# Taking up two expert results per token block: one two-row load and a VectorE addition instead of a load and an accumulating transfer

## The chip, the core and the metric

The kernel runs on one core of a Trainium2 chip. The core has a matrix engine (TensorE, in the profile PE, its weight loads PEld), VectorE (DVE), ScalarE (ACT), GpSimd (POOL) and SyncE (SP), and 16 DMA engines that work off the transfers which SyncE and GpSimd issue. SBUF is the memory on the chip with 128 partitions; PSUM receives what TensorE computes, in eight banks; DRAM is outside. The metric is device time in microseconds (us), the median of several executions.

## The reference

A graph network with mixture-of-experts layers over 3125 nodes (tokens) and 103125 directed edges. Cut to what matters:

```python
h = relu(layernorm(x)) @ W_in + b_in                     # 3125 x 256
for l in range(3):
    agg = segment_sum(h[src], dst) / deg                 # mean over neighbours
    logits = concat([h, agg]) @ router_W[l] + router_b[l]
    vals, idx = top_k(logits, 2); gates = softmax(vals)  # 2 of 8 experts
    # 4 weak experts: relu(agg @ W + b); 4 strong: relu(agg @ W1 + b1) @ W2 + b2
    moe = sum over the two chosen experts of gate * expert(agg)
    h = h + sigmoid(h @ conf_W[l] + conf_b[l]) * moe
return x + h @ W_out + b_out                             # 3125 x 128
```

## The kernel before

The tokens are cut into NB = 25 blocks of 128 (the last has 53). A first part builds the adjacency as a dense matrix in DRAM (`at_scratch`, 800 KB for a block of destinations). Then come three layers, each with the same phases:

- Phase A: for each block the mean over neighbours, as matrix products with the adjacency block, then routing. GpSimd scatters each token's row twice to the slots of its two experts.
- Phase B: each expert takes its slots in units of 256 rows. The results, already times gate and confidence, are scattered by GpSimd to the DRAM tensor `results` (`token_results` in the profile). It has for each layer l and each choice k (0 or 1) the 3125 rows of 256 float32 numbers. After the last real unit GpSimd also issues scatters of padding units.
- Phase C (layers 0 and 1): for each block b the new h is h + result 0 + result 1. After the third layer this is done in the last stage of the program (the block `c3`), with the output projection.

Phase C by engine. SyncE (`fetch_block`, the DMA at L979) waits on the semaphore `combined` until the buffer `y_got[:, v]`, v = b % 4, is free, and loads result 0 of the block, 128 KB. GpSimd (`add_results`, L988) waits for this load (`got[v]`) and issues a second transfer, 128 KB too, that adds result 1 onto the buffer while it writes (`accum_op=ALU.add`), and counts on `summed[v]`. VectorE (`combine`) adds the two parts of h (h is kept as a high and a low part) into `h_new` (L998), computes in phase C the low part of the block before (`lower`, L1715, passed in as `between`), drains, waits for `summed[v]` and adds `y_got` to `h_new` (L1003). L1715 waits ahead for ScalarE's high part. A wait by `hold` is two things: the wait (L109) and a count on the semaphore `held`; where the value to wait for depends on a loop's counter, register arithmetic stands ahead (L108). TensorE then transposes the new block (L142) and, one block behind, computes its share of the router's logits (L149); ScalarE copies the high part (L1507), the transposed block (L131) and the logits (L135). `h_new` has two buffers, and L998 waits until the block before the last is transposed.

The order in SyncE's queue at the start of phase C: the loads of blocks 0 to 3; then a wait until all scatters of phase B, padding too, have landed (`every_quad_sent`); then two loads of the adjacency for the next layer (`load_first`, L1200, 800 KB each); then the loads of blocks 4 to 24, each waiting for `combined`. GpSimd's queue has phase B's scatters (L1357) and then the accumulating transfers. On VectorE blocks 1 to 20 are a loop of four blocks a turn, the last four are written out. A join of all engines ends phase C; phase A of the next layer follows (L1551 and L1553, with a drain between, compute its mean).

The last stage: SyncE loads x, the weights and the bias of the output, then results with the same `fetch_block`; VectorE first adds the output's bias to x in 25 additions (L1929), then per block runs `combine` (no `between`) and, one block behind, adds TensorE's product to x (`finish`, L1935). TensorE transposes (L142) and multiplies by W_out (L1962); ScalarE copies the transposed block (L1919). In phases A and B the memory under `y_got` serves as `x_rows` and `agg_out`; in the last stage `y_got` is a tensor of its own.

Of the kernel before, what the change touches and what calls it, by code (L numbers as in the profile page):

```python
# [25 lines left out]
F32 = mybir.dt.float32  # L26
# [6 lines left out]
ALU = mybir.AluOpType  # L33
AX = mybir.AxisListType

P = 128
# [3 lines left out]
def gnn_program(nc, x, edges, dst, w_in, b_in, route_w, route_b, pieces, weak_b, b1, b2, w_out, b_out, out):  # L40
    N, IN = x.shape
    E = edges.shape[0]
    LAYERS, _, KR, NE1 = route_w.shape
# [5 lines left out]
    H = KH * P  # L49
# [29 lines left out]
    with ExitStack() as ctx:  # L79
        def sb(name, shape, dt, c=ctx):  # L80
            return c.enter_context(nc.sbuf_tensor(name, list(shape), dt))

        def sem(name):
            return ctx.enter_context(nc.semaphore(name))
# [22 lines left out]
        def hold(eng, s, value):  # L107
            eng.wait_ge(s, value)  # L108
            eng.sem_inc(held, 1)  # L109
# [839 lines left out]
        GOT = 4  # L949
        assert (NB - 1) % GOT == 0  # L950
        got = [sem(f"got{i}") for i in range(GOT)]
        summed = [sem(f"summed{i}") for i in range(GOT)]
        GFIRST, GOTHER = (NB - 1) // GOT + 1, (NB - 1) // GOT
        FIRST, SECOND = TRIPS + 1, TRIPS
        SC = 5
# [7 lines left out]
        def blocks_in_turn(eng, step):  # L963

            with eng.Fori(0, (NB - 1) // GOT) as i:
                for v in range(GOT):
                    step(GOT * i + v, v, i, P)
            step(NB - 1, 0, (NB - 1) // GOT, LROWS)

        def got_count(l, v, i):  # L970
            return 16 * ((GOTHER if v else GFIRST) * l + i + 1)

        def result_rows(l, k, b, rows):
            at = results[0:LAYERS * 2 * N, :].rearrange("(l k n) f -> l k n f", l=LAYERS, k=2)
            return at[bass.ds(l, 1), k, bass.ds(b * P, rows), :].rearrange("o p f -> p (o f)")

        def fetch_block(sp, y_got, l, b, v, rows):
            hold(sp, combined, NB * l + b + 1)
            sp.dma_start(y_got[0:rows, v], result_rows(l, 0, b, rows)).then_inc(got[v], 16)  # L979

        def fetch_results(sp, y_got, l):
            blocks_in_turn(sp, lambda b, v, i, rows: fetch_block(sp, y_got, l, b, v, rows))

        def add_results(pool, y_got, l):

            def both(b, v, i, rows):
                hold(pool, got[v], got_count(l, v, i))
                nc.gpsimd.dma_start(y_got[0:rows, v], result_rows(l, 1, b, rows), accum_op=ALU.add  # L988
                                    ).then_inc(summed[v], 16)
            blocks_in_turn(pool, both)  # L990

        def combine(dve, y_got, l, b, v, i, rows=P, between=None):

            n = NB * (l + 1) + b
            R = slice(0, rows)
            hold(dve, hT_done, n + 1)
            hi, lo = (t[R, bass.ds(b, 1)].rearrange("p o f -> p (o f)") for t in (h_hi, h_lo))
            nc.vector.tensor_tensor(h_new[R, v % 2], hi, lo, ALU.add)  # L998
            if between is not None:
                between()  # L1000
            dve.drain()
            hold(dve, summed[v], got_count(l, v, i))
            nc.vector.tensor_tensor(h_new[R, v % 2], h_new[R, v % 2], y_got[R, v], ALU.add).then_inc(new_ready, 1)  # L1003
            return dve.drain()

        def in_pairs(eng, step):
# [6 lines left out]
        with ExitStack() as c2:  # L1013
# [19 lines left out]
            v = pool_f[:, H:H + 2 * TOK].rearrange("p (u n) -> p u n", u=2)  # L1033
            agg_out = pool_f[:, 3 * H:3 * H + AGG * 2 * WIDE].rearrange("p (u k f) -> p u k f", u=AGG, k=2)
            x_rows = pool_f[:, 3 * H:3 * H + RING * 2 * WIDE].rearrange("p (u s f) -> p u s f", u=RING, s=2)
            y_got = pool_f[:, 3 * H:3 * H + GOT * H].rearrange("p (u f) -> p u f", u=GOT)

            stage_f = sb2("stage", [P, 4 * H], F32)
            stage = stage_f[:].rearrange("p (u f) -> p u f", u=2)
# [128 lines left out]
            def layers(phase_a, phase_b, phase_c, eng):  # L1168
                with eng.Fori(0, LAYERS - 1) as l:
                    phase_a(l)  # L1170
                    phase_b(l, False)
                    phase_c(l)
                    join(eng, l + 1)
                phase_a(LAYERS - 1)
                phase_b(LAYERS - 1, True)
# [121 lines left out]
            @block.gpsimd  # L1297
            def _(pool):
                pool.sem_inc(agg_free, AGG)
                nc.gpsimd.memset(pool_f[:], 0.0)  # L1300
                for t in (sums[0], sums[1], before_f):
                    nc.gpsimd.memset(t[:], 0.0)
                nc.gpsimd.iota(unit_no[:], pattern=[[1, UNITS + 3]], base=0, channel_multiplier=0,
                               allow_small_or_imprecise_dtypes=True)
                nc.gpsimd.iota(token_no[:], pattern=[[P, NB], [N, 2]], base=0, channel_multiplier=1,
                               allow_small_or_imprecise_dtypes=True)
                pool.drain()
                pool.sem_inc(y_free, 2)
                for p in range(2):
                    pool.sem_inc(x_in[p], 1)  # L1310
                for q in range(YRING):
                    nc.gpsimd.dma_start(results[LAYERS * 2 * N:LAYERS * 2 * N + P, :], agg_hi).then_inc(y_out[q], 16)
                    pool.wait_ge(y_out[q], 16)
                pool.sem_inc(zeroed, 1)

                def phase_a(l):
                    nc.gpsimd.dma_start(bias[:, 0:NWEAK, :], weak_b[bass.ds(l, 1)].to_broadcast([P, NWEAK, H])
                                        ).then_inc(small_in, 16)
                    nc.gpsimd.dma_start(bias[:, NWEAK:NE, :], b2[bass.ds(l, 1)].to_broadcast([P, NSTRONG, H])
                                        ).then_inc(small_in, 16)  # L1320
                    nc.gpsimd.dma_start(b1_sb[:], b1[bass.ds(l, 1)].rearrange("o p u -> p (o u)")).then_inc(small_in, 16)

                    def scatter(b, v):
                        n = NB * l + b
                        hold(pool, slot_ready, n + 1)
                        for k in range(2):
                            if k == 1:
                                hold(pool, twin_ready, n + 1)
                            nc.gpsimd.indirect_dma_start(  # L1329
                                out=slot_x[:], out_offset=bass.IndirectOffsetOnAxis(ap=slot_now[:, v % 2, k:k + 1], axis=0),  # L1330
                                in_=agg_out[:, v, k], in_offset=None,
                                bounds_check=XROWS - 1, oob_is_err=False).then_inc(scattered, 16)
                        hold(pool, scattered, 32 * (n + 1))
                        pool.sem_inc(agg_free, 1)

                    pool.wait_ge(s_cleared, 2 * TRIPS * 16)
                    scatter(0, 0)
                    with pool.Fori(0, (NB - 1) // AGG) as i:
                        for k in range(AGG):
                            scatter(AGG * i + 1 + k, (1 + k) % AGG)  # L1340

                def phase_b(l, last):
                    units, _, _, quads_before = before_layer(pool)
                    total, _ = pairs_of(pool, counts_of(pool, l), 0)
                    quads = quads_of(pool, total)
                    def landed(q, quads_so_far):

                        hold(pool, y_out[q], 32 * quads_so_far + 16)
                        pool.sem_inc(y_free, 1)

                    with pool.Fori(0, quads) as i:
                        for q in range(YRING):
                            U = YRING * i + q
                            landed((q + 2) % YRING, quads_before + i + q // 2)
                            for s in range(2):
                                hold(pool, y_final, 2 * (units + 3 * l + U) + s + 9)
                                nc.gpsimd.indirect_dma_start(  # L1357
                                    out=results[:], out_offset=bass.IndirectOffsetOnAxis(ap=dest[:, q, s:s + 1], axis=0),
                                    in_=y_sb[:, q, s], in_offset=None, bounds_check=LAYERS * 2 * N - 1, oob_is_err=False
                                    ).then_inc(y_out[q], 16)  # L1360
                    landed(2, quads_before + quads)

                layers(phase_a, phase_b, lambda l: add_results(pool, y_got, l), pool)

            @block.scalar
            def _(act):
# [505 lines left out]
        with ExitStack() as c3:  # L1872
            L = LAYERS - 1
            x_all = sb("x_out", [P, NB, OUT], F32, c3)
            y_got = sb("y_got", [P, GOT, H], F32, c3)
            w_out_sb = sb("w_out_sb", [P, KH, OUT], F32, c3)
            b_out_sb = sb("b_out_sb", [P, OUT], F32, c3)
            o_in = sem("o_in")
# [8 lines left out]
            def _(sp):  # L1887
# [16 lines left out]
                sp.wait_ge(o_ready, NB + 2)  # L1904
                sp.dma_start(out[(NB - 1) * P:N, :], x_all[0:LROWS, NB - 1]).then_inc(o_stored, 16)
                sp.wait_ge(o_stored, 16 * ((NB - 1) // GROUP + 1))

            @block.gpsimd
            def _(pool):
                add_results(pool, y_got, L)  # L1910

            @block.scalar
            def _(act):
# [93 lines left out]
```

## Time and profile before

| | |
|---|---|
| median of 3 executions | 1618.55 us (1617.05 to 1620.61) |
| the profiled execution: its time | 1615.73 us |
| its span from first to last instruction | 1614.1 us |
| TensorE's mean granted clock | 0.884 of full speed |
| busy: PE, PEld | 1286.1 us (80%), 1001.4 us (62%) |
| busy: DVE, ACT, POOL | 952.6 us (59%), 953.2 us (59%), 573.0 us (35%) |
| transfers | 222.96 MB, mean 138 GB/s |

Busy shares are means over stages that are bound by different things. For a change within one stage the rows of that stage count: what an engine waited for there, and how its instructions lie in time. All start times are microseconds from the start of the profiled span.

### The profile page before, as it was taken

The numbers are of one execution on the slowest core, as the hardware profiler recorded it, in microseconds if no ns is written. First come the engines' busy times: TensorE is split into PE (matmuls) and PEld (weight loads), VectorE is DVE, ScalarE is ACT, GpSimd is POOL, SyncE is SP. The second block draws the span as 40 slices with busy tenths as digits, with TensorE's granted clock in tenths as the row PEclk, the third lists the DMA queues.
The fourth block names the chain that finished last, engine by engine and source line by source line (L and its number), as shares of the span: only waits on it lengthen the run. The fifth ranks groups of instructions, "written<-read, shape, count | busy, mean of one in ns | idle before, by whom it ended". The sixth has DMA issues, their size and how long they took to land. (4 is left out here: it accounts for less than half of the span.)

```text
span 1614.1 us, 43478 instructions
## 1 busy us (share of the span) xinstructions
PE 1286.1 (80%) x7809; PEld 1001.4 (62%) x7809; DVE 952.6 (59%) x3966; ACT 953.2 (59%) x2177; POOL 573.0 (35%) x684
## 2 busy tenths in 40 slices
PE   4898999976999668965699995695579996679636
PEld 4644444435777458964577774595567775579524
DVE  7798999962666555544366655553536666455334
ACT  3677777764666367853466654674456663567501
POOL 5366455002222243233122233624312322442322
PEclk8899999997999889985699997998569998899855
DMA  2055576564655243226456533523745662442265
GB/s 71 6 153 156 158 198 196 168 210 161 201 200 202 85 140 88 86 62 147 121 168 202 202 125 115 157 66 94 141 127 189 209 203 83 138 117 77 59 136 107
DMA packets 142379, 222.96 MB, mean 138 GB/s; under 512 B 32391, under 2 KB 110239, under 8 KB 142280
## 3 DMA queue, kind: packets, MB, share of 16 engines
q1 hardware_dynamic: 110872, 167.02, 35.0%
q0 software_dynamic: 31408, 54.84, 12.2%
q8 instruction: 35, 0.57, 0.1%
q14 instruction: 64, 0.52, 0.1%
HBM read 130.48 MB, written 96.12 MB: 140 GB/s over the span
## 5 line engine op out<-in xcount | busy, mean ns | idle before, releaser
L1774 PE MATMUL bank<-h_parts,shared 128*128 128x512 f32 x1875 | 491.3, 410 | 28.1 <-ACT shared L1385 28.0
L1774 PEld LDWEIGHTS bank<-h_parts,shared 128*128 128x128 f32 x1875 | 341.6, 191 | 95.5 <-issue 28.6
L1357 POOL DMA_INDIRECT token_results<-at_in_sb,dest x192 | 188.0, 979 | 287.4 <-ACT at_in_sb L1463 254.7
L1329 POOL DMA_INDIRECT slot_inputs<-phase_buffer,slot_now x150 | 147.3, 982 | 386.5 <-DVEq L1607 270.0
L1385 ACT ACTIVATE shared<-at_in_sb 128x640 fp32r<-128x640 f16 x375 | 242.6, 725 | 12.6 <-issue 6.3
L618 DVE TENSOR_SCALAR oh_m<-iota_m,key_m 128x400 f16<-128x400 f16 x980 | 234.7, 317 | 1.6 <-issue 1.1
L716 PE MATMUL bank<-oh_m,oh_s 128*128 128x400 f16 x980 | 198.4, 333 | 22.5 <-DVE oh_m L618 10.5
L716 PEld LDWEIGHTS bank<-oh_m,oh_s 128*128 128x128 f16 x980 | 85.2, 97 | 114.4 <-issue 67.2
L142 PE MATMUL bank<-identf,h_new 128*128 128x128 f32 x200 | 62.4, 412 | 111.8 <-DVE h_new L1003 111.4
L493 ACT ACTIVATE oh_s<-bank 128x512 f16<-128x512 f32 x250 | 143.9, 597 | 0.9 <-PE bank L730 0.5
L480 ACT ACTIVATE piece<-bank 128x400 f16<-128x400 f32 x196 | 99.3, 506 | 66.1 <-PE bank L716 52.3
L1801 PE MATMUL bank<-identf,hT 128*128 128x128 f32 x360 | 67.1, 289 | 85.7 <-ACT hT L1455 84.5
L1399 ACT ACTIVATE phase_buffer<-bank 128x256 f32<-128x256 f32 x75 | 28.9, 386 | 177.3 <-PE bank L1746 177.3
L436 POOL DMA_DIRECT2D ed<-in_edges x96 | 114.1, 1193 | 40.9 <-issue 40.9
L1843 PE MATMUL bank<-w_hi,shared 128*128 128x256 f32 x608 | 117.8, 291 | 1.9
L1825 PE MATMUL bank<-shared,w_hi 128*128 128x256 f32 x608 | 112.2, 287 | 6.7 <-DVE shared L1664 6.7
L142 PEld LDWEIGHTS bank<-identf,h_new 128*128 128x128 f32 x200 | 33.4, 202 | 122.8 <-DVE h_new L1003 117.1
L1687 DVE TENSOR_TENSOR shared<-phase_buffer,shared 128x256 fp32r<-128x256 f32 x152 | 64.7, 426 | 76.0 <-ACT shared L1482 76.0
L1463 ACT ACTIVATE at_in_sb<-at_in_sb,phase_buffer x174 | 82.9, 504 | 40.2 <-DVE at_in_sb L1669 36.7
L1664 DVE TENSOR_TENSOR shared<-bank,shared 128x256 fp32r<-128x256 f32 x180 | 72.9, 423 | 54.4 <-ACT shared L1448 49.8
L1455 ACT ACTIVATE hT<-phase_buffer 128x512 f32 (+1 forms) x93 | 58.7, 631 | 72.6 <-DMA phase_buffer<-slot_inputs 37.4
L1801 PEld LDWEIGHTS bank<-identf,hT 128*128 128x128 f32 x360 | 41.1, 146 | 95.6 <-issue 95.5
(199 smaller groups left out, 2469.2 us busy)
## 6 DMA issues: line engine op xcount, KB each, us to landing
at_in_sb<-at_scratch SPq DMA_DIRECT2D x75, 800.0 KB, 4.8
slot_inputs<-fill SPq DMA_DIRECT2D x24, 1161.0 KB, 8.5
phase_buffer<-slot_inputs SPq DMA_DIRECT2D x96, 258.0 KB, 2.9
at_scratch<-piece SPq DMA_DIRECT2D x25, 800.0 KB, 3.8
stage<-in_pieces SPq DMA_DIRECT2D x60, 256.0 KB
phase_buffer<-token_results SPq DMA_DIRECT2D x48, 128.0 KB, 2.5
phase_buffer<-token_results POOLq DMA_DIRECT2D x48, 128.0 KB, 3.5
token_results<-at_in_sb,dest POOLq DMA_INDIRECT x192
```

The source lines that it names most:

```text
L436: pool.dma_start(ed[:, par, g * CH:(g + 1) * CH, :], edges[bass.ds(first, CAP), :].rearrange("(p k) two -> p k two", k=CH)).then_inc(ed_in ...
L480: nc.scalar.activation(piece[:, slot, :, (gi % GP) * WIN:(gi % GP + 1) * WIN], bank[gi % 4][:, 0:MW].rearrange("p (s d) -> p s d", d=WIN), ...
L493: nc.scalar.activation(oh_s[:, half, GRP * g:GRP * (g + 1)].rearrange("p c n -> p (c n)"), bank[6 + g % 2][:], ACT.Relu).then_inc(hot_s_re ...
L618: last = nc.vector.tensor_scalar(oh_m[:, gi % HOTS, c], iota_m[:], key_m[:, par, s:s + 1], None, ALU.is_equal)
L716: last = nc.tensor.matmul(bank[gi % 4][:, 0:MW], oh_s[:, half, gi * CH + c], oh_m[:, gi % HOTS, c], start=(c == 0), stop=(c == CH - 1))
L1329: nc.gpsimd.indirect_dma_start(out=slot_x[:], out_offset=bass.IndirectOffsetOnAxis(ap=slot_now[:, v % 2, k:k + 1], axis=0), in_=agg_out[:, ...
L1357: nc.gpsimd.indirect_dma_start(out=results[:], out_offset=bass.IndirectOffsetOnAxis(ap=dest[:, q, s:s + 1], axis=0), in_=y_sb[:, q, s], in ...
L1385: last = nc.scalar.activation(at_r[:, u].rearrange("p s d -> p (s d)")[:, cols], at[:, cols], ACT.Copy)
L1774: last = nc.tensor.matmul(bank[u][:, 0:2 * H], at_r[:, slot, s, :], h_parts[:, s].rearrange("p k f -> p (k f)"), start=(a + s == 0), stop= ...
L1801: last = nc.tensor.transpose(bank[x_bank[s]][:, k * P:(k + 1) * P], x_now[:, s, k * P:(k + 1) * P], identf[:])
L1825: last = nc.tensor.matmul(bank[unit_bank[f]][:, 0:TOK], w[:, NWEAK + KH * (e - NWEAK) + k, f * P:(f + 1) * P], a[:, k].rearrange("p s n -> ...
L1843: last = nc.tensor.matmul(bank[3 + s][:, 0:H], a[:, f, s * P:(s + 1) * P], w[:, q, cols], start=(f + j == 0), stop=(f == KF - 1 and j == 2))
```

## The change

The source view of `result_rows` now spans both choices, so that one load of SyncE brings both results of a block side by side, 256 KB with two rows of 1 KB for each token. `y_got` has room for both (in phase C it lies over more of the memory that phase B uses, still within the same tensor). GpSimd's transfers, `add_results` and the semaphores `summed` are gone. `combine` waits for the load, adds result 1 to result 0 on VectorE behind `between` and ahead of the drain, and then adds the sum to `h_new` as before. The last stage has no GpSimd part any more.

```diff
-        summed = [sem(f"summed{i}") for i in range(GOT)]
...
-        def result_rows(l, k, b, rows):
+        def result_rows(l, b, rows):
+
             at = results[0:LAYERS * 2 * N, :].rearrange("(l k n) f -> l k n f", l=LAYERS, k=2)
-            return at[bass.ds(l, 1), k, bass.ds(b * P, rows), :].rearrange("o p f -> p (o f)")
+            return at[bass.ds(l, 1), :, bass.ds(b * P, rows), :].rearrange("o k p f -> p (o k) f")
...
-            sp.dma_start(y_got[0:rows, v], result_rows(l, 0, b, rows)).then_inc(got[v], 16)
+            sp.dma_start(y_got[0:rows, v], result_rows(l, b, rows)).then_inc(got[v], 16)
...
-        def add_results(pool, y_got, l):
-
-            def both(b, v, i, rows):
-                hold(pool, got[v], got_count(l, v, i))
-                nc.gpsimd.dma_start(y_got[0:rows, v], result_rows(l, 1, b, rows), accum_op=ALU.add
-                                    ).then_inc(summed[v], 16)
-            blocks_in_turn(pool, both)
...
             if between is not None:
                 between()
+            hold(dve, got[v], got_count(l, v, i))
+            nc.vector.tensor_tensor(y_got[R, v, 0], y_got[R, v, 0], y_got[R, v, 1], ALU.add)
             dve.drain()
-            hold(dve, summed[v], got_count(l, v, i))
-            nc.vector.tensor_tensor(h_new[R, v % 2], h_new[R, v % 2], y_got[R, v], ALU.add).then_inc(new_ready, 1)
+            nc.vector.tensor_tensor(h_new[R, v % 2], h_new[R, v % 2], y_got[R, v, 0], ALU.add).then_inc(new_ready, 1)
             return dve.drain()
...
-            y_got = pool_f[:, 3 * H:3 * H + GOT * H].rearrange("p (u f) -> p u f", u=GOT)
+            y_got = pool_f[:, 3 * H:3 * H + GOT * 2 * H].rearrange("p (u k f) -> p u k f", u=GOT, k=2)
...
-                layers(phase_a, phase_b, lambda l: add_results(pool, y_got, l), pool)
+                layers(phase_a, phase_b, lambda l: None, pool)
...
-            y_got = sb("y_got", [P, GOT, H], F32, c3)
+            y_got = sb("y_got", [P, GOT, 2, H], F32, c3)
...
-            @block.gpsimd
-            def _(pool):
-                add_results(pool, y_got, L)
```

## Rows read from the trace of the kernel before

**Rows 1.** Waits, whole span: engine line waited for: us in total, times, longest

```profile
DVE h_new L1003 <- DMA phase_buffer<-token_results: 39.1, 15, 15.3
```

**Rows 2.** Timeline, start of phase C, layers 0 and 1: start, us, instruction [idle before]

```profile
720.30 2.38 SPq L979 DMA_DIRECT2D phase_buffer<-token_results  x4
...
726.32 3.73 POOL L988 DMA_DIRECT2D phase_buffer<-token_results  x4 [0.89 <-issue]
...
726.90 0.93 SPq L1200 DMA_DIRECT2D at_in_sb<-at_scratch  x2
...
732.41 0.42 DVE L1003 TENSOR_TENSOR h_new<-h_new,phase_buffer 128x256 f32<-128x256 f32 x1 [15.29 <-DMA phase_buffer<-token_results]
...
1125.85 0.93 SPq L1200 DMA_DIRECT2D at_in_sb<-at_scratch  x2
```

**Rows 3.** Windows: length, busy us of each engine, PEclk, DMA share, GB/s

```profile
721.20:724.20 3.00, 0.00 (x0) 0.00 (x0) 0.00 (x0) 0.00 (x0) 2.23 (x3) 0.50 0.61 175
728.90:734.10 5.20, 0.69 (x2) 0.29 (x2) 1.03 (x3) 0.79 (x2) 1.14 (x2) 0.50 1.04 332
```

**Rows 4.** Line 1003, both phases C and blocks 4 to 20: duration, first and last start

```profile
L1003 DVE TENSOR_TENSOR h_new<-h_new,phase_buffer x50: 416/426/427, 732.4 to 1182.8; 128x256 f32<-128x256 f32 x48, 53x256 f32<-53x256 f32 x2
...
L1003 DVE TENSOR_TENSOR h_new<-h_new,phase_buffer x17: 426/426/426, 741.2 to 774.9; 128x256 f32<-128x256 f32 x17
...
L1003 DVE TENSOR_TENSOR h_new<-h_new,phase_buffer x17: 424/426/427, 1139.9 to 1173.6; 128x256 f32<-128x256 f32 x17
```

**Rows 5.** Timeline of VectorE, blocks 7 and 8 of layer 0's phase C

```profile
747.09 0.42 DVE L1715 TENSOR_TENSOR h_parts<-h_new,h_parts 128x256 f32 x1
747.69 0.43 DVE L1003 TENSOR_TENSOR h_new<-h_new,phase_buffer 128x256 f32<-128x256 f32 x1 [0.19 <-issue]
748.64 0.43 DVE L998 TENSOR_TENSOR h_new<-h_parts 128x256 f32 x1 [0.52 <-issue]
748.98 0.42 DVE L1715 TENSOR_TENSOR h_parts<-h_new,h_parts 128x256 f32 x1
749.75 0.43 DVE L1003 TENSOR_TENSOR h_new<-h_new,phase_buffer 128x256 f32<-128x256 f32 x1 [0.35 <-DMA phase_buffer<-token_results]
```

**Rows 6.** Line 108 on VectorE's sequencer, 749.4 to 749.7: ns, start

```profile
L108 DVEq FUSED_REGOPS  x1: 129/129/129, 749.5 to 749.5; - x1
```

**Rows 7.** Timeline, last three blocks of layer 0's phase C

```profile
780.45 0.43 DVE L1003 TENSOR_TENSOR h_new<-h_new,phase_buffer 128x256 f32<-128x256 f32 x1 [1.93 <-DMA phase_buffer<-token_results]
...
782.25 0.43 DVE L1003 TENSOR_TENSOR h_new<-h_new,phase_buffer 128x256 f32<-128x256 f32 x1 [0.19 <-issue]
...
784.35 0.42 DVE L1003 TENSOR_TENSOR h_new<-h_new,phase_buffer 53x256 f32<-53x256 f32 x1 [0.32 <-DMA phase_buffer<-token_results]
```

**Rows 8.** Timeline of the last stage: its start and two blocks

```profile
1545.28 5.13 DVE L1929 TENSOR_TENSOR x_out<-x_out,b_out_sb 128x128 f32<-128x128 f32 x25 [24.38 <-DMA b_out_sb<-in_b_out]
...
1576.94 0.42 DVE L1003 TENSOR_TENSOR h_new<-h_new,y_got 128x256 f32<-128x256 f32 x1 [0.19 <-issue]
...
1577.79 0.64 PE L142 MATMUL bank<-identf,h_new 128*128 128x128 f32 x2
...
1578.91 0.43 DVE L998 TENSOR_TENSOR h_new<-h_parts 128x256 f32 x1 [0.37 <-issue]
...
1579.62 0.43 DVE L1003 TENSOR_TENSOR h_new<-h_new,y_got 128x256 f32<-128x256 f32 x1 [0.29 <-issue]
...
1580.14 0.65 PE L142 MATMUL bank<-identf,h_new 128*128 128x128 f32 x2
```

**Rows 9.** DMA issues, page: tensors, queue, count, KB each, median us to landing

```profile
phase_buffer<-slot_inputs SPq DMA_DIRECT2D x96, 258.0 KB, 2.9
...
phase_buffer<-token_results POOLq DMA_DIRECT2D x48, 128.0 KB, 3.5
```

**Rows 10.** Timeline, phase A of layer 1: two operations with a drain between

```profile
803.16 0.48 DVE L1551 TENSOR_SCALAR phase_buffer<-bank,rdeg 128x256 f32<-128x256 f32 x1 [9.06 <-PE bank L1774]
803.74 0.48 DVE L1553 SCALAR_TENSOR_TENSOR phase_buffer<-bank,rdeg,phase_buffer 128x256 f32<-128x256 f32 x1
```

## The prediction, made before the result was known

> **What bounds the kernel now.** The change touches only the stages in which every block of 128 tokens takes up its two expert results: phase C of layers 0 and 1 (25 blocks each) and the last stage (25 blocks). The rest of the span, some nine tenths, runs as before, so I read the trace of these stages alone and ask at each point which wait ends last.
>
> First the table of waits [rows 1]: over all blocks VectorE's final addition (L1003) waits for the accumulating transfer only 15 times, 39.1 us in sum. Most transfers are hidden behind the ring of four buffers, and the question is where those 15 waits lie.
>
> Then the order of events at the start of layer 0's phase C [rows 2]. SyncE issues the first four loads of results at 720.30. GpSimd's queue has the last scatters of phase B ahead, so its four accumulating transfers come only at 726.32, at 0.9 us each. SyncE issues two loads of the adjacency for the next layer, 800 KB each, at 726.90. The first final addition starts at 732.41, after 15.29 us of waiting, and 6.1 us after the transfer that it needs was issued, where the median lands in 3.5 [rows 9]. The windows say why [rows 3]: the first loads moved at 175 GB/s between 721.2 and 724.2, but from 728.9 to 734.1 the DMA engines are full, at 332 GB/s, with the adjacency and the accumulating transfers together. In layer 1 the adjacency is issued at 1125.85 [rows 2].
>
> Then the steady part [rows 4]: block 4 to block 20 take 33.7 us in both layers, 2.11 us a block. In a plain block [rows 5] L1715 starts 0.60 us ahead of L1003 (0.42 us of work, a gap of 0.19); 0.95 us after the start of L1003 comes L998 of the next block, and 0.34 us later L1715. L998 lasts 0.43, so L1715, which has a wait and a count ahead of it but no drain, starts before L998 has ended. The idle time there has no releaser but "issue": it is VectorE's own drains and sequencer. In this part VectorE's chain sets the pace. Two blocks in four have 0.35 ahead of L1003 in place of 0.19 [rows 5]: the sequencer works out the value that it waits for, 0.129 us at 749.5, behind the drain [rows 6].
>
> In the last blocks of the phase, which run faster, transfers come late again: 1.93 us idle ahead of the addition at 780.45, where the next has 0.19 [rows 7].
>
> In the last stage TensorE sets the pace [rows 8]: transposes start at 1577.79 and 1580.14, 2.35 us apart, though the additions they need start 2.68 apart. The first addition ends at 1577.36, 0.43 us ahead of its transpose, the second at 1580.05, 0.09 ahead. If a transpose needs 0.05 of this, three blocks in four have 0.38 us to spare and the one behind the loop's branch 0.04.
>
> **The change part by part.** It removes 75 accumulating transfers and GpSimd from the chain: VectorE waits for SyncE's load itself. It doubles that load to 256 KB. It adds 75 additions of 128x256 on VectorE, behind L1715 and ahead of the drain, with the wait (and the arithmetic for it) in front of them. Queued behind this wait are L1003 and the next block's additions, as behind the old one.
>
> *Start of phase C.* The load for block 0 is issued at 720.30 as before; the nearest row for its size, 258 KB, lands in 2.9 us [rows 9], so at 723.2. At 175 GB/s [rows 3] each further load takes 1.5 us, less than a block. The new addition and its drain take about 0.55, so L1003 of block 0 starts at 723.8, 8.6 us earlier. Four blocks of 2.2 us would bring block 4 to 732.6. But its load is behind the adjacency in SyncE's queue, and that stays at 726.90, since SyncE waits there for GpSimd's scatters. Full flow begins 2 us after that issue [rows 3]; the 1.6 MB, less 0.1 MB of the ramp, take 4.5 us at 332 GB/s, and block 4's 256 KB 0.8 us (at 332) to 1.5 (at 175). It lands at about 734.6 and its L1003 starts at 735.2, 8.3 us after the adjacency's issue. Before it was 741.2 [rows 4]: 6.0 us gained. In layer 1, 1125.85 + 8.3 = 1134.15 against 1139.9: 5.75. Together 11.75 us. Bounds: nothing holds block 4 (732.6, 2.6 us more for each layer); or it lands 2 us later.
>
> *The steady blocks.* The new addition follows L1715 as L1715 follows L998: it starts 0.34 us behind and takes 0.43. Behind it stands a drain without a wait or a count. The nearest rows with only a drain between are L1551 and L1553: 803.16 + 0.48 to 803.74, 0.10 us [rows 10]. L1715 to L1003 takes 0.34 + 0.43 + 0.10 = 0.87 us where it took 0.60: 0.27 more in the two plain blocks. In the two others it took 0.77 [rows 5]; the arithmetic now lies ahead of the drain, under L1715's run, so 0.10 more. The mean is 0.18; for 16 blocks in each of two layers 5.8 us lost. Bounds for a block: 0.08 (a still smaller gap), and 0.43 + 0.19 = 0.62 (nothing overlaps and the gap stays). I take the lower part since L998 and L1715 show an overlap with a wait between two additions.
>
> A rule speaks against the change here. The row: L998 runs 0.43 us and L1715 starts 0.34 us after it [rows 5]. The Trainium skill, page "VectorE: DVE Perf Modes", section "The DRAIN you can't avoid", says that the next operation does not start until the pipeline has emptied, that semaphores between operations cost nothing extra, and that operations are to be saved rather than semaphores; an operation that is not held starts earlier. The row agrees on the semaphore and shows the earlier start. Read strictly, 0.43 in place of 0.34, the rule would make the loss of the steady blocks 8.7 us in place of 5.8.
>
> *The last blocks of phase C.* The idle time of 1.93 falls to 0.19 [rows 7]: 1.7 us; in layer 1, whose four blocks take 9.2 us against 9.4 (block 20 by [rows 4], the last L1003 by [rows 4, 7]), 1.5. The cost is 8 x 0.27 = 2.1. Net 1.1 gained.
>
> *The last stage.* VectorE's 25 additions of the bias hold its start until 1545.28 + 5.13 [rows 8]; the first loads of results, 1 MB, flow meanwhile (3.2 us at 332 GB/s), so nothing is gained. L998 to L1003 takes 0.71 [rows 8] and then 0.34 + 0.43 + 0.10 = 0.87: 0.16 us later. That fits the 0.38 to spare for three blocks in four; for the fourth 0.12 pass on, 6 times, with 0.2 for the first block and as much for plain blocks with a smaller gap: 1.2 us lost. Bounds: nothing, and 0.62 - 0.38 = 0.24 for each of 25 blocks plus the 1.2, about 7.
>
> *The rest.* GpSimd's issues vanish, but nobody waited for them outside the waits above. Phase A's start is held by the join behind the last block and moves with it.
>
> Sum: - 11.75 + 5.8 - 1.1 + 1.2 = - 5.85 us. The profiled execution took 1615.73 us (span 1614.1), 2.8 less than the median of 1618.55; the sum gives 1609.9 for it and 1612.7 for the median.
>
> **Rivals.** They differ mostly in d, the cost of the new addition per block of phase C. Against gains of 11.75 + 3.2 = 14.95 us stand 40 d, 1.2 in the last stage, and from d = 0.38 on 25 (d - 0.38) more.
>
> *A, the forecast:* d about 0.2 over all 40 blocks (0.08 to 0.25): 3.7 to 10.5 us faster. Chance 0.56.
>
> *B, no measurable change:* additions don't overlap here, or the arithmetic isn't hidden, d 0.26 to 0.41. With 0.43 in place of 0.34 d is 0.27 and the time 1618.55 - 14.95 + 10.8 + 1.2 = 1615.6; with the whole gap too about 0.36, and 1619.2. For it: the 0.19 may belong to the drain alone. Against: rows 5, where L1715 starts early behind a wait. Chance 0.24. The first of these times is what the skill's section named above would give, read strictly.
>
> *C, slower:* the place is VectorE's chain in a steady block; from d = 0.41 on the change loses over 0.2%, and at 0.62, with nothing overlapping, the time is 1618.55 - 14.95 + 24.8 + 1.2 + 6.0 = 1635.6. For it: VectorE sets the pace of 50 blocks and gets more work there. Against: the overlap in rows 5. Chance 0.14.
>
> *D, faster still:* block 4's load isn't held behind the adjacency. Then 5.2 us more, 1607.5. For it: nothing in the rows shows two transfers of SyncE in strict order. Against: even a transfer from GpSimd's own queue came late while the adjacency flowed. Chance 0.06.
>
> **How the numbers follow.** A change of under 0.2% (3.2 us) can't be told from none. Faster holds A and D: 0.62. Same is B, 0.24, slower C, 0.14. The time is A's, 1612.7, and A's own range 1608 to 1615. For 8 in 10 the range reaches from D's time through B, 1607.5 to 1620; most of C lies beyond.
>
> **What would show it.** The first L1003 of phase C some 3.5 us after the first load's issue, not 12. A stall of 2 to 3 us ahead of block 4 in both layers. Blocks 4 to 20 in 36.6 us, not 33.7. The new addition 0.34 us behind L1715 and L1003 0.53 behind it. No wait for DMA after block 4. The last stage's beat at 2.35 to 2.4. The prediction is wrong if L1003 comes later than 0.6 behind the new addition, if the stall ahead of block 4 is over 5 us, or if the transposes of the last stage wait for L1003 in every block.

## The result and the profile after

The changed kernel takes 1605.56 us (median of 4, 1602.85 to 1605.94) against 1618.78 for the kernel before in the same comparison: ratio 0.9915, 95% interval 0.9897 to 0.9932, 13.2 us faster. The prediction had 1612.7 with a range of 1607.5 to 1620: the direction was right, the size less than half of what came, and the time lies outside the range.

The profiled execution took 1605.94 us, 9.8 less than the one of before, with a span of 1604.3. I cut both traces at the same events. Lengths of the stretches in us:

| stretch | before | after | difference | predicted |
|---|---|---|---|---|
| layer 0: first load of results to L1003/L996 of block 4 | 20.9 | 14.5 | -6.4 | -6.0 |
| layer 1: the same | 20.2 | 14.3 | -5.9 | -5.75 |
| blocks 4 to 20, both layers | 67.4 | 71.7 | +4.3 | +5.8 |
| blocks 20 to 24, both layers | 18.6 | 16.5 | -2.2 | -1.1 |
| block 24 to the first copy of the next phase A, both | 14.8 | 10.3 | -4.5 | 0 |
| last stage: first bias addition to the end | 68.8 | 69.5 | +0.7 | +1.2 |
| sum | | | -13.9 | -5.85 |

The remaining stretches, where nothing was changed, are together 4.1 us longer in this one execution. They vary by several us from one execution to the next: SyncE's first load of phase C starts anywhere from 716.8 to 725.6 us in the thirteen profiled executions of this study, though no edit touches what runs ahead of it. The record has a hint: of the 19 executions of the kernel before that go with runs 1 to 4, the shortest, 1612.55 us, has a mean granted TensorE clock of 0.889 and the longest, 1625.79 us, of 0.878. That the clock makes the difference was not shown. The stretches that were changed repeat to some tenths of a us (run 9).

The start of layer 0's phase C after the change, the timeline in the same columns as [rows 2]; L994 is the new addition, L996 the final one (L1003 before), L1193 the adjacency:

```profile
721.99 2.52 SPq L979 DMA_DIRECT2D phase_buffer<-token_results  x4
...
724.85 0.43 DVE L994 TENSOR_TENSOR phase_buffer<-phase_buffer 128x256 f32<-128x256 f32 x1 [6.03 <-DMA phase_buffer<-token_results]
725.35 0.42 DVE L996 TENSOR_TENSOR h_new<-h_new,phase_buffer 128x256 f32<-128x256 f32 x1
...
728.61 0.95 SPq L1193 DMA_DIRECT2D at_in_sb<-at_scratch  x2
...
736.00 0.42 DVE L994 TENSOR_TENSOR phase_buffer<-phase_buffer 128x256 f32<-128x256 f32 x1 [2.38 <-DMA phase_buffer<-token_results]
736.49 0.43 DVE L996 TENSOR_TENSOR h_new<-h_new,phase_buffer 128x256 f32<-128x256 f32 x1
```

The first block's data is there 2.9 us after the issue, the final addition 3.4 us after it instead of 12.1. Block 4 waits 2.38 us and comes 7.9 us behind the adjacency's issue (predicted 8.3). The table of waits has only four waits of the new addition for a load in both phases together, against the 15 of [rows 1] (us in total, times, longest):

```profile
DVE phase_buffer L994 <- DMA phase_buffer<-token_results: 17.1, 4, 6.5
```

A steady block, VectorE's timeline, against [rows 5]:

```profile
740.09 0.43 DVE L990 TENSOR_TENSOR h_new<-h_parts 128x256 f32 x1 [0.53 <-issue]
740.43 0.42 DVE L1708 TENSOR_TENSOR h_parts<-h_new,h_parts 128x256 f32 x1
740.76 0.42 DVE L994 TENSOR_TENSOR phase_buffer<-phase_buffer 128x256 f32<-128x256 f32 x1
741.26 0.43 DVE L996 TENSOR_TENSOR h_new<-h_new,phase_buffer 128x256 f32<-128x256 f32 x1
742.20 0.43 DVE L990 TENSOR_TENSOR h_new<-h_parts 128x256 f32 x1 [0.52 <-issue]
```

The new addition starts 0.33 us behind L1708, before that has ended, with a wait between; L996 starts 0.50 behind it. The block is 2.11 us long, 0.21 more than a plain block before. Over blocks 4 to 20, line 996 by windows, as [rows 4]:

```profile
L996 DVE TENSOR_TENSOR h_new<-h_new,phase_buffer x17: 424/426/427, 736.5 to 772.4; 128x256 f32<-128x256 f32 x17
...
L996 DVE TENSOR_TENSOR h_new<-h_new,phase_buffer x17: 424/426/427, 1128.7 to 1164.6; 128x256 f32<-128x256 f32 x17
```

35.9 us in place of 33.7: 0.14 us a block, where the forecast had 0.18. The plain blocks take 0.22 more, and the two in four that had the arithmetic behind the drain about 0.06.

What the prediction priced at nothing is the join behind phase C. The drains that each engine issues to join, before (line, queue, count, ns, first and last start):

```profile
L960 POOLq DRAIN  x2: 8206/8225/8244, 781.7 to 1180.1; - x2
L960 DVEq DRAIN  x2: 431/431/431, 785.5 to 1184.0; - x2
L960 PEldq DRAIN  x2: 885/902/920, 786.5 to 1184.9; - x2
L960 ACTq DRAIN  x2: 202/202/203, 787.5 to 1185.9; - x2
```

and after:

```profile
L959 POOLq DRAIN  x2: 5291/5332/5374, 727.1 to 1119.2; - x2
...
L959 DVEq DRAIN  x2: 431/431/431, 781.7 to 1174.1; - x2
L959 PEldq DRAIN  x2: 885/902/920, 782.7 to 1175.0; - x2
L959 ACTq DRAIN  x2: 203/203/203, 783.7 to 1176.1; - x2
```

Before, GpSimd's drain starts at 781.7, together with the issue of its last accumulating transfer, and it lasts 8.2 us, up to 789.9. ScalarE, the next latest, is done at 787.7. So GpSimd held all engines for 2.2 us at the end of each phase C, though the last transfer itself had landed by 784.3, where VectorE used it [rows 7]. After the change GpSimd's drain stands at 727.1, over 50 us ahead of those of VectorE, TensorE and ScalarE. The first copy of phase A in layer 1, before and after:

```profile
793.32 0.17 DVE L1532 COPY next_slot<-region 128x8 f32<-128x8 f32 x1 [7.37 <-issue]
```

```profile
787.22 0.17 DVE L1525 COPY next_slot<-region 128x8 f32<-128x8 f32 x1 [5.10 <-issue]
```

Its idle time is 2.27 us shorter, in both kernels put down to "issue", not to GpSimd. Behind the second join, ahead of layer 2, the profile does name what ended the wait, GpSimd's drain before and ScalarE's after, 2.21 us shorter:

```profile
1188.65 0.17 DVE L1532 COPY next_slot<-region 128x8 f32<-128x8 f32 x1 [4.25 <-POOLq L960]
```

```profile
1176.55 0.17 DVE L1525 COPY next_slot<-region 128x8 f32<-128x8 f32 x1 [2.04 <-ACTq L959]
```

The first join's stretch is 3.1 us longer than the second's in both kernels; what fills these 3.1 us is open.

The last stage after the change, against [rows 8]:

```profile
1568.72 0.43 DVE L990 TENSOR_TENSOR h_new<-h_parts 128x256 f32 x1 [0.37 <-issue]
1569.07 0.42 DVE L994 TENSOR_TENSOR y_got<-y_got 128x256 f32<-128x256 f32 x1
1569.56 0.43 DVE L996 TENSOR_TENSOR h_new<-h_new,y_got 128x256 f32<-128x256 f32 x1
1570.04 0.29 PEld L142 LDWEIGHTS bank<-identf,h_new 128*128 128x128 f32 x2 [0.17 <-DVE h_new L996]
```

```profile
1567.61 0.63 PE L142 MATMUL bank<-identf,h_new 128*128 128x128 f32 x2
...
1570.04 0.69 PE L142 MATMUL bank<-identf,h_new 128*128 128x128 f32 x2
...
1572.45 0.63 PE L142 MATMUL bank<-identf,h_new 128*128 128x128 f32 x2
```

The block behind the loop's branch reaches TensorE late, and its transpose waits for L996: 2.43 us between transposes and 2.41 to the next, in place of 2.35 and 2.37; the other two intervals of a turn stay as they were. 24 blocks, by their final additions, take 56.9 us against 56.2.

### The profile page after: what moved, and what is told of

Same layout as the page of the kernel before. It is cut to its first block and busy times, and to the rows that moved or that the text cites. A ratio compares the mean times of both kernels' runs of the same rounds, so it can differ in the third digit from the quotient of the medians.

```text
span 1604.3 us, 43166 instructions
## 1 busy us (share of the span) xinstructions
PE 1291.7 (81%) x7809; PEld 1005.1 (63%) x7809; DVE 977.9 (61%) x4041; ACT 953.9 (59%) x2177; POOL 507.6 (32%) x609
## 5 line engine op out<-in xcount | busy, mean ns | idle before, releaser
L1456 ACT ACTIVATE at_in_sb<-at_in_sb,phase_buffer x174 | 82.6, 504 | 40.7 <-DVE at_in_sb L1662 37.8
L142 PEld LDWEIGHTS bank<-identf,h_new 128*128 128x128 f32 x200 | 33.7, 204 | 115.0 <-DVE h_new L996 108.6
L1544 DVE TENSOR_SCALAR phase_buffer<-bank,rdeg 128x256 f32<-128x256 f32 x75 | 36.3, 484 | 108.0 <-PE bank L1767 107.5
```

The source lines that it names most:

```text
L142: last = nc.tensor.transpose(turned[:, k * P:(k + 1) * P], h_new[:, u, k * P:(k + 1) * P], identf[:])
```

## The experiments

Each ratio compares with executions of the kernel before that were timed along with the run, and can differ a little from the quotient of two medians given here. The stretch lengths come from one profiled execution each.

**1. The join, from the kernel before.** GpSimd counts itself in without its drain.

```diff
-        def join(eng, n):
+        def join(eng, n, drained=True):
...
-            eng.drain().then_inc(phase_end, 1)
+            if drained:
+                eng.drain().then_inc(phase_end, 1)
+            else:
+                eng.sem_inc(phase_end, 1)
...
-                    join(eng, l + 1)
+                    join(eng, l + 1, eng is not nc.gpsimd)
```

> The kernel before, but GpSimd counts itself into the join at the end of phase C without its drain (all its transfers have landed by then, since VectorE waits for each). Theory D (the profile of before shows GpSimd's drain 8.2 us long, ending 2.3 us after every other engine had joined): both joins open 2.3 us earlier, 4.5 us in all, ratio 0.9972, and the stretch from the last final addition to the first copy of the next layer falls from 9.0 and 5.9 us to 6.7 and 3.6. Rival F (the stretch is the fetching of instructions, or the transfers' contention at the end): no change, ratio 1.000.

Measured: 1614.74 us, ratio 0.9974 (0.9958 to 0.9990), 4.4 us faster. VectorE's timeline at the end of layer 0's phase C (L1006 is the final addition, L1535 the copy):

```profile
790.25 0.42 DVE L1006 TENSOR_TENSOR h_new<-h_new,phase_buffer 53x256 f32<-53x256 f32 x1 [0.28 <-issue]
...
796.92 0.17 DVE L1535 COPY next_slot<-region 128x8 f32<-128x8 f32 x1 [5.07 <-issue]
```

6.7 us, and 3.6 in layer 1, as in the changed kernel. Theory D of this run holds, F falls: the 4.5 us come from GpSimd's drain alone.

**2. The join, from the changed kernel.** GpSimd gets one small transfer at the end of phase C.

```diff
-                layers(phase_a, phase_b, lambda l: None, pool)
+                def phase_c(l):
+                    hold(pool, combined, NB * (l + 1) + GOT)
+                    nc.gpsimd.dma_start(results[bass.ds(LAYERS * 2 * N + LROWS * l, LROWS), :], fill[0:LROWS, 0:H]
+                                        ).then_inc(late, 16)
+
+                layers(phase_a, phase_b, phase_c, pool)
+                pool.wait_ge(late, 16 * (LAYERS - 1))
```

> The changed kernel, with one small transfer (53 KB, to rows that nobody reads) that GpSimd issues when the last block of phase C is done, ahead of its drain. Theory D: the drain takes some 8 us again from 0.6 us behind the last block and opens each join about 6 us late: 11 to 12 us slower than the changed kernel, so about 1617 us, ratio to before 0.999. Rival F: the join doesn't move, ratio 0.9915 as for the changed kernel.

Measured: 1613.87 us, ratio 0.9968 (0.9953 to 0.9982), some 8 us slower than the changed kernel (0.9915). GpSimd's drain, and the copy behind the join:

```profile
L960 POOLq DRAIN  x2: 5987/6008/6029, 780.9 to 1176.3; - x2
```

```profile
790.21 0.17 DVE L1532 COPY next_slot<-region 128x8 f32<-128x8 f32 x1 [9.07 <-issue]
```

The join opens 4.0 us late in both layers (10.7 and 7.6 us behind block 24, where the changed kernel has 6.7 and 3.6). The mechanism is as stated, its size was not: with a plain transfer of 53 KB the drain takes 6.0 us, not the 8.2 with an accumulating one, and the run loses 8 us, not 11 to 12. A single transfer that phase C doesn't wait for costs 4 us at the join by its issuer's drain.

**3. The adjacency ahead of block 4.**

```diff
+                    for v in range(GOT):
+                        fetch_block(sp, y_got, l, GOT + v, v, P)
                     every_quad_sent()
                     load_first(l + 1)
-                    with sp.Fori(1, (NB - 1) // GOT) as i:
+                    with sp.Fori(2, (NB - 1) // GOT) as i:
```

> The changed kernel, with SyncE's two adjacency loads (and the wait for GpSimd's scatters ahead of them) behind the loads of blocks 4 to 7. Theory Q (block 4's load queues behind the adjacency): the 2.4 us stall ahead of block 4 is gone in both layers and none comes at block 8; 4 to 5 us faster than the changed kernel, ratio to before 0.9887. Rival R (block 4's load is slow for another reason, or block 8 stalls instead): within 1 us of the changed kernel.

Measured: 1599.87 us, ratio 0.9895 (0.9878 to 0.9911), 3 us faster than the changed kernel by the two ratios, whose intervals overlap. The timeline (SyncE, VectorE) of layer 0:

```profile
720.14 11.13 SPq L979 DMA_DIRECT2D phase_buffer<-token_results  x8
...
731.88 0.92 SPq L1193 DMA_DIRECT2D at_in_sb<-at_scratch  x2
732.08 0.42 DVE L994 TENSOR_TENSOR phase_buffer<-phase_buffer 128x256 f32<-128x256 f32 x1 [0.18 <-issue]
732.57 0.43 DVE L996 TENSOR_TENSOR h_new<-h_new,phase_buffer 128x256 f32<-128x256 f32 x1
```

Block 4 comes 12.4 us behind the first load in place of 14.5; the stall is gone, in layer 1 too. Theory Q holds for block 4. In this execution block 8 of layer 0 waited 0.8 us for its load, which Q had ruled out, and blocks 4 to 20 took 36.8 us; in the repetition (run 10 below) there was no such wait and it was 35.9.

**4. The price of the addition.** The line of the new addition is taken out, so this kernel leaves result 1 out of h.

```diff
-            nc.vector.tensor_tensor(y_got[R, v, 0], y_got[R, v, 0], y_got[R, v, 1], ALU.add)
```

> The changed kernel without the 75 new additions: result 1 is loaded but left out of h, so a part of the computation is missing. It prices the addition. Theory V (0.14 us a block in the steady part, 0.2 in the last blocks, 0.7 us in the last stage, as the two profiles say): 32 x 0.14 + 16 x 0.2 + 0.9 = about 8 us faster than the changed kernel. Rival W (the full 0.42 us and a drain each, hidden so far by something else): over 18 us faster.

Measured: 1594.44 us, ratio 0.9868 (0.9847 to 0.9888): 7.6 us faster than the changed kernel by the two ratios, 11 by the medians, 13 by the stretches of the two profiles. The total doesn't decide between the theories; the steady blocks do. Line 995 (the final addition), blocks 4 to 20:

```profile
L995 DVE TENSOR_TENSOR h_new<-h_new,phase_buffer x17: 424/425/427, 733.0 to 763.9; 128x256 f32<-128x256 f32 x17
...
L995 DVE TENSOR_TENSOR h_new<-h_new,phase_buffer x17: 424/425/426, 1117.8 to 1148.7; 128x256 f32<-128x256 f32 x17
```

30.9 us, where V has 33.7: less than the kernel before, though VectorE runs the same operations. Against this, the addition costs (35.9 - 30.9) / 16 = 0.31 us a block, also less than the 0.42 and a drain of W. What V called its price, 0.14, is net of a gain of (33.7 - 30.9) / 16 = 0.17. VectorE's wait and its arithmetic now stand ahead of the drain, and run 5 tests whether that is the gain.

**5. The place of the wait alone, in the kernel before.**

```diff
-            dve.drain()
             hold(dve, summed[v], got_count(l, v, i))
+            dve.drain()
```

> The kernel before, with VectorE's wait for the accumulating transfer (and the register arithmetic for it) ahead of the drain in place of behind it; nothing else. Theory M (the changed kernel paid 0.31 us a block for its addition and got 0.17 back from the moved wait, since without the addition its steady part took 30.9 us against 33.7 before): blocks 4 to 20 take about 31 us in each layer, 2.7 less, and about 5 to 6 us less in all, ratio 0.9966; some of it may be lost to transfers that now come late. Rival N (the addition costs 0.14 by itself and the wait's place does nothing): 33.7 us as before, ratio 1.000.

Measured: 1612.05 us, ratio 0.9978 (0.9962 to 0.9994). Blocks 4 to 20 take 32.8 us in layer 0 and 31.8 in layer 1. A plain block took 1.78 us, but the timeline also has new waits for transfers:

```profile
753.57 0.42 DVE L1003 TENSOR_TENSOR h_new<-h_new,phase_buffer 128x256 f32<-128x256 f32 x1
...
756.11 0.43 DVE L1003 TENSOR_TENSOR h_new<-h_new,phase_buffer 128x256 f32<-128x256 f32 x1 [0.74 <-DMA phase_buffer<-token_results]
```

Theory M holds in the plain blocks, 1.78 us in place of 1.90, with the loss that it named: one line moved is worth 3.6 us in the kernel before, not the 5 to 6 forecast. I put the rest down to these late accumulating transfers; no run shows that by itself.

**6. The addition without its overlap.**

```diff
+            dve.drain()
             hold(dve, got[v], got_count(l, v, i))
             nc.vector.tensor_tensor(y_got[R, v, 0], y_got[R, v, 0], y_got[R, v, 1], ALU.add)
             dve.drain()
```

> The changed kernel with one more drain, ahead of the wait for the load, so that the new addition stands alone between two drains, its wait's arithmetic exposed. Theory M: a block goes from L1715's end over the old gap (0.19 or 0.35 us), the addition (0.43) and a gap of 0.07, so 0.50 us more than before the change; blocks 4 to 20 take about 41.7 us, 5.8 more than in the changed kernel, and the whole about 16 us more, 1621 us, ratio 1.001. Rival O (operations never overlap on this engine, drain or not): within 2 us of the changed kernel.

Measured: 1623.27 us, ratio 1.0032 (1.0017 to 1.0046). VectorE's timeline, and the windows' line for blocks 4 to 20:

```profile
748.96 0.42 DVE L1709 TENSOR_TENSOR h_parts<-h_new,h_parts 128x256 f32 x1
749.57 0.42 DVE L995 TENSOR_TENSOR phase_buffer<-phase_buffer 128x256 f32<-128x256 f32 x1 [0.18 <-issue]
750.07 0.42 DVE L997 TENSOR_TENSOR h_new<-h_new,phase_buffer 128x256 f32<-128x256 f32 x1
```

```profile
L997 DVE TENSOR_TENSOR h_new<-h_new,phase_buffer x17: 424/425/426, 731.7 to 773.7; 128x256 f32<-128x256 f32 x17
```

42.0 us for the 41.7 of M, and the last stage's 24 blocks take 60.5 in place of 56.9. This is the condition of the prediction's rival C: with the addition between two drains, and the wait's arithmetic exposed, the steady blocks pay 0.52 us each against the kernel before, which is now the faster one. Where the addition stands decides whether the change wins.

**7 and 8. The addition on GpSimd.**

The edit of run 7, cut; in run 8 the line with `hold(dve, summed[v]` stands ahead of the drain, and the edit of run 3 is added.

```diff
+                hold(pool, got[v], got_count(l, v, i))
+                nc.gpsimd.tensor_tensor(y_got[0:rows, v, 0], y_got[0:rows, v, 0], y_got[0:rows, v, 1], ALU.add
+                                        ).then_inc(summed[v], 1)
...
-            hold(dve, got[v], got_count(l, v, i))
-            nc.vector.tensor_tensor(y_got[R, v, 0], y_got[R, v, 0], y_got[R, v, 1], ALU.add)
             dve.drain()
+            hold(dve, summed[v], (GOTHER if v else GFIRST) * l + i + 1)
```

> The two-row load of the changed kernel, but GpSimd, idle in this phase, adds the two results of a block in place of VectorE, which waits for it behind the drain as in the kernel before. If GpSimd needs less than 2 us a block: blocks 4 to 20 at 33.7 us as before, the early start, the short join, about 5 us faster than the changed kernel, ratio 0.988. Rival: GpSimd's addition takes more than 2.1 us, or slows VectorE's, and sets the pace: slower than the changed kernel.

> The additions on GpSimd as in the run before it, with VectorE's wait ahead of its drain, and the adjacency's loads behind those of blocks 4 to 7. If the parts add up: blocks 4 to 20 at 31 us, no stall at block 4, 1605.5 - 11 - 5 = 1589 us, ratio 0.982. Rival: GpSimd's addition sets the pace or the last stage's start loses to it: over 1600 us.

Measured: 1618.60 us, ratio 1.0009 (0.9992 to 1.0026), and 1611.41, ratio 0.9967 (0.9949 to 0.9985): both slower than the changed kernel, where about 5 and 16 us less were expected. In run 8 blocks 4 to 20 take 37.0 and 37.9 us in place of 31. The timeline of run 7, where VectorE's L1716 lasts 0.95 us, and GpSimd's line:

```profile
738.58 0.42 DVE L999 TENSOR_TENSOR h_new<-h_parts 128x256 f32 x1 [0.53 <-issue]
738.67 0.92 POOL L989 TENSOR_TENSOR phase_buffer<-phase_buffer 128x256 f32<-128x256 f32 x1 [2.00 <-DMA phase_buffer<-token_results]
738.92 0.95 DVE L1716 TENSOR_TENSOR h_parts<-h_new,h_parts 128x256 f32 x1
```

```profile
L989 POOL TENSOR_TENSOR phase_buffer<-phase_buffer x50: 715/741/974, 724.6 to 1175.9; 128x256 f32<-128x256 f32 x48, 53x256 f32<-53x256 f32 x2
```

GpSimd's 0.74 us is short enough, but VectorE's additions get longer beside it: blocks 4 to 20 take 38.1 and 37.4 us in place of the 33.7 hoped for. In layer 0 VectorE's 49 operations of these blocks take 25.5 us, where 49 of 0.425 would take 20.8, which covers the 4.4 lost. L1716 ends at 739.87, 0.28 after GpSimd at 739.59. Two blocks later L1716 starts first, at 743.77, and then GpSimd's addition is the long one:

```profile
743.77 0.42 DVE L1716 TENSOR_TENSOR h_parts<-h_new,h_parts 128x256 f32 x1
743.80 0.97 POOL L989 TENSOR_TENSOR phase_buffer<-phase_buffer 128x256 f32<-128x256 f32 x1 [1.78 <-DMA phase_buffer<-token_results]
```

The Trainium skill, page "SBUF — State Buffer", section "SBUF: two separate sides", says that a VectorE operation with two SBUF inputs and a GpSimd operation that reads SBUF take turns on a shared pair of ports, each for its whole instruction, and that the one that starts first gets them. The rows agree on the turns and on who comes first; that L1716 ends only 0.28 us behind GpSimd, less than its own 0.42, leaves open how much of it waited. GpSimd's queue also has the last scatters ahead of the first addition (6.3 us from first load to final addition in place of 3.4), and its drain is long again, 6.1 us with no transfer of GpSimd's at the end of the phase: the first copy comes 8.7 us behind block 24, 2.0 later than in the changed kernel.

**9 and 10. The changed kernel and experiment 3 again, on one chip.**

> The changed kernel unchanged, beside the next two on one chip: ratio 0.9915 again, and in the profile the same stretches as before: 14.4 us from the first load to the final addition of block 4, 35.9 us for blocks 4 to 20, join stretches of 6.7 and 3.6 us.

> The changed kernel with the adjacency's loads behind those of blocks 4 to 7, once more, to compare it with the changed kernel on the same chip: 4 to 5.5 us faster than that (a stall of 2.2 us gone from each layer), ratio 0.988 to 0.989.

Measured: 1605.86 us, ratio 0.9914 (0.9893 to 0.9935), and 1601.65, ratio 0.9887 (0.9864 to 0.9911). The stretches of the changed kernel repeat: 14.5 and 14.2 us to block 4, 35.9 and 35.8 for blocks 4 to 20, 6.9 and 3.6 for the joins. With the adjacency later 12.3 us to block 4 in both layers and 35.9 and 35.8 for blocks 4 to 20: 4.2 us faster than the changed kernel by the medians and 4.4 by the stretches. The intervals of the two ratios overlap; both times (runs 3 and 10) this kernel came out as the fastest complete version here.

**11. The adjacency later, in the kernel before.** The edit of experiment 3, made to the kernel before.

> The kernel before, with the adjacency's loads behind the loads of blocks 4 to 7. Theory C (the first accumulating transfers land 6.1 us after their issue and not 3.5 since the adjacency flows beside them): the first final addition comes 2.5 us earlier in each layer, about 9.5 us after the first load, and up to 5 us are gained, ratio 0.997. Rival G (only the scatters in GpSimd's queue ahead of them make them late): the first final addition stays at 12 us after the first load, ratio 1.000.

Measured: 1621.31 us, ratio 1.0014 (0.9999 to 1.0029). VectorE's timeline in layer 0:

```profile
731.12 0.43 DVE L1003 TENSOR_TENSOR h_new<-h_new,phase_buffer 128x256 f32<-128x256 f32 x1 [12.31 <-DMA phase_buffer<-token_results]
...
748.34 0.43 DVE L1003 TENSOR_TENSOR h_new<-h_new,phase_buffer 128x256 f32<-128x256 f32 x1 [4.54 <-DMA phase_buffer<-token_results]
```

The first final addition comes 9.2 us after the first load in place of 12.1, 9.0 in layer 1 in place of 11.4: theory C holds for the start, and the first accumulating transfer, issued at 728.02, is used 3.1 us later and not 6.1. But the adjacency, now issued at 738.82, meets the chain of load and accumulating transfer from block 6 on: the addition of block 6 waits 4.54 us for a transfer issued at 742.28, and blocks 4 to 20 take 39.2 and 37.8 us. The gain is given back. The same edit that saves 4 us with one transfer a block saves nothing with two in a row. My account of it, which no run tests by itself: per block the chain before needed a load (2.4 us) and, from GpSimd's issue, the second landing (3.4), so two landings had to fit into the ring's four blocks (8.4 us), where the changed kernel has one.

## Why the prediction was wrong

The step that failed is "The rest": "GpSimd's issues vanish, but nobody waited for them outside the waits above. Phase A's start is held by the join behind the last block and moves with it." The join's own length was taken as fixed. It was held by GpSimd's drain, 8.2 us from the issue of the last accumulating transfer, and gave 2.25 us in each layer when the transfers went: 4.5 of the 8.1 us by which the stretches (13.9) exceed the sum (5.85). Run 1 takes out that drain alone and gets them in the kernel before; run 2 gives GpSimd a late transfer ahead of its drain and loses 8. With this term the forecast would have been 1608.2. I had read who waits for GpSimd's transfers and not what GpSimd itself does behind them: the drains of the join by engine, and the copy at 1188.65, whose wait the profile of the kernel before puts down to GpSimd's drain, would have shown it.

The other steps, one by one:

- The start of phase C: right in mechanism and size. The first block at 3.4 us, a stall of 2.4 us at block 4, 6.4 and 5.9 us gained for 6.0 and 5.75. Run 3 shows that the adjacency ahead in SyncE's queue makes that stall, and run 11 that it also delayed the first accumulating transfers of the kernel before.
- The steady blocks: the overlap and the hidden arithmetic are as forecast, 0.14 us a block for 0.18, 1.5 us over both layers. The gap behind the addition was 0.08 us where I took 0.10 from L1551 and L1553. The strict reading of the rule on drains that the prediction took from the Trainium skill (0.43 us in place of 0.34) is not borne out: L994 starts 0.33 us after L1708. (Its advice to save operations rather than semaphores stands on the same page, in the section "Rules for kernel authors".) Runs 4 and 5 show the two halves of this small number, 0.31 paid and 0.17 given back.
- The last blocks: 2.2 us gained for 1.1. The waits went, and they had cost more than charged. Before, the first of these four blocks took 1.95 us and a later one that waits for nothing 1.80 [rows 7]: 7.35 us, where they took 9.4 and 9.2, so an estimate of 3.9 us of waits for the 3.2 of the forecast. The eight additions then cost 16.5 - 14.7 = 1.8 us for 2.1. No run measures the two parts by themselves.
- The last stage: 0.7 us lost for 1.2. The first block's final addition comes 0.2 us later, as charged. From the first transpose to the last the stage is 0.45 us longer: the block behind the branch passes on about 0.1 us a turn for 0.12, and the 0.2 charged for the plain blocks didn't come.

Rival D, that block 4's load isn't held, fell with run 3; its time of 1607.5 is near the measured one by accident. Of B and C, B's condition doesn't hold in the steady blocks, and C is what run 6 is. The difference of the profiled executions, 9.8 us, is smaller than that of the medians, 13.2, and than that of the changed stretches, 13.9; the stretches that weren't touched were 4.1 us longer in that execution, and why stays open.

## What to carry to other kernels

A join costs what its slowest engine needs to drain, not what its last useful instruction needs: ask for each engine's drain ahead of a barrier, and keep late work, transfers above all, off GpSimd's queue near one, or count it in without a drain where others have seen its transfers land. An addition is cheap on a busy engine if it stands with others ahead of one drain, with its wait in front; the same addition behind a drain of its own turned a gain of 0.9% into a loss of 0.3% (run 6). Where several small waits make up a chain, look at what else is in the same queue: a large transfer that isn't urgent belongs behind the small ones that are, unless the small ones have no slack left.

## What the hardware showed that I had not expected

- GpSimd's drain took 8.2 us when it began together with the issue of an accumulating transfer, 6.0 with a plain one of 53 KB, 6.1 with the last of its additions (run 7), and 5.3 when it began 0.9 us after the issue of its last scatter. Counted from the start of GpSimd's last instruction, the last three all end 6.0 to 6.3 us later, so a transfer is not needed for a long drain. VectorE's, TensorE's and ScalarE's took 0.4, 0.9 and 0.2. What GpSimd's waits for was not settled.
- A wait and register arithmetic placed ahead of VectorE's drain instead of behind it saved 0.12 us in plain blocks (run 5) and more where there was arithmetic, 0.17 in the mean (run 4), though in these blocks VectorE had nothing to wait for.
- A VectorE addition of 128x256 grew from 0.42 to 0.95 us beside a GpSimd addition, and a GpSimd one from 0.74 to 0.97 (run 7).
